# Row sums of x on ScalarE alone, with a new stream order, in a quantised attention and FFN kernel

**Trace summary.** One profiled execution on the slowest core, in us unless ns is written; L12 is line 12 of the kernel. 1 busy time (PEld: TensorE's weight loads), 2 busy tenths in 40 slices (PEclk: granted clock), 3 DMA queues, 4 the chain that ended last, 5 costly groups with the idle time before them and its releaser, 6 DMA issues.

```text
span 210.8 us, 2289 instructions; the slowest of 8 cores (207.0 to 210.8 us)
## 1 busy us (share of the span) xinstructions
PE 118.2 (56%) x714; PEld 85.9 (41%) x714; DVE 159.9 (76%) x221; ACT 150.6 (71%) x238; POOL 129.7 (62%) x90
## 2 busy tenths in 40 slices
PE   5400035534330000000039999699999999999994
PEld 2000025322220000000027777155556989888883
DVE  0257578999999999999889999846998799651111
ACT  2499999999999808997977888779957783600000
POOL 1233476999975101939999689999989996100000
PEclk9999999999999999999999999889999999999999
DMA  4999999999999999999999999599980001111111
GB/s 124 266 322 325 348 351 334 345 339 331 336 367 320 367 345 348 351 334 296 274 376 322 358 331 317 157 291 303 334 351 3 28 25 53 48 52 53 50 50 54
DMA packets 9377, 52.59 MB, mean 249 GB/s; under 512 B 1042, under 2 KB 3090, under 8 KB 3348
## 3 DMA queue, kind: packets, MB, share of 16 engines
q1 hardware_dynamic: 9364, 52.44, 74.3%
HBM read 50.34 MB, written 2.10 MB: 249 GB/s over the span
## 4 chain that ended last, share of the span: by engine, by line
DVE 27%; PE 22%; DMA 21%; ACT 12%; issue 12%; POOL 4%; ACTq 1%; SPq 1%; DVEq 0%; POOLq 0%
PE ps_f L969 10%; PE ps_att L901 10%; DMA ctxo<-c_own 9%; DVE cmx L676 8%; DMA wq<-c_rest 7%; DMA xo<-x_own 5%; DVE ctxo L732 4%; ACT ps_att L541 4%; ACT f_hi L530 3%; DVE wq L741 2%; DVE sqm L681 2%; ACT ps_t L594 2%; DVE dscr L798 2%; POOL dscr L453 2%; PE ps_t L862 2%
## 5 line engine op out<-in xcount | busy, mean ns | idle before, releaser
L862 PE MATMUL ps_t<-ident,nbuf 128*128 128x128 f32 x128 | 23.9, 349 | 37.1 <-POOL nbuf L443 22.6
L969 PE MATMUL ps_f<-f_hi,xnT 128*128 128x256 f16 x256 | 42.9, 273 | 0.2 <-DVE f_lo L836 0.2
L862 PEld LDWEIGHTS ps_t<-ident,nbuf 128*128 128x128 f32 x128 | 19.8, 182 | 42.8 <-POOL nbuf L443 31.5
L969 PE MATMUL ps_f<-f_lo,xnT 128*128 128x256 f16 x128 | 34.9, 273 | 0.0
L901 PE MATMUL ps_att<-wq,xqT 128*128 128x512 bf16 x128 | 31.7, 394 | 1.8 <-DVE xo L773 1.3
L681 DVE TENSOR_REDUCE sqm<-ps_att 128x1 f32<-128x1024 f32 x22 | 26.6, 1215 | 6.3 <-ACT ps_att L541 6.2
L887 PE MATMUL ps_t<-ident,sc 128*128 128x128 f32 x4 | 1.5, 372 | 48.0 <-DVE sc L709 31.4
L969 PEld LDWEIGHTS ps_f<-f_hi,xnT 128*128 128x128 f16 x256 | 25.0, 98 | 3.3 <-issue 0.4
L844 DVE SCALAR_TENSOR_TENSOR xo<-ps_f,sc,xo 128x256 f32<-128x256 f32 x16 | 7.7, 481 | 17.5 <-PE ps_f L969 17.4
L887 PEld LDWEIGHTS ps_t<-ident,sc 128*128 128x128 f32 x4 | 0.6, 158 | 49.0 <-issue 48.4
L901 PEld LDWEIGHTS ps_att<-wq,xqT 128*128 128x128 bf16 x128 | 12.7, 101 | 17.3 <-issue 4.0
(11 more groups left out here) (131 smaller groups left out, 341.7 us busy)
## 6 DMA issues: line engine op xcount, KB each, us to landing
stage<-x_rest SPq DMA_DIRECT2D x8, 1024.0 KB, 17.9
stage<-c_rest SPq DMA_DIRECT2D x8, 1024.0 KB, 13.0
stage<-fac SPq DMA_DIRECT2D x8, 1024.0 KB, 19.7
ctxo<-fac SPq DMA_DIRECT2D x6, 1024.0 KB, 9.0
xo<-x_own SPq DMA_DIRECT2D x4, 1024.0 KB, 11.7
ctxo<-c_own SPq DMA_DIRECT2D x4, 1024.0 KB, 21.5
wq<-x_rest SPq DMA_DIRECT2D x4, 1024.0 KB, 22.5
wq<-c_rest SPq DMA_DIRECT2D x3, 1024.0 KB, 12.9
```

What stands on the lines that cost most here:

```text
L862: last = pe.transpose(dst[:, k * P:(k + 1) * P], src[:, k * P:(k + 1) * P], ident[:, :])
L969: last = pe.matmul(dst, nT[:, t, s, k * P:(k + 1) * P], ff[:, cb, k, :], start=(k == 0 and i == 0), stop=(k == KT - 1 and i == len(parts) ...
```

**Timings so far.**

- time, median of 3 runs: 215.04 us (213.56 to 215.62)
- the profiled execution's own time: 212.68 us
- its span on the slowest core: 210.8 us (all cores 207.0 to 210.8)
- busy: PE, DVE, ACT, POOL: 118.2, 159.9, 150.6, 129.7 us
- DMA: 52.59 MB, mean 249 GB/s
- chain that ended last: DVE 27%, PE 22%, DMA 21%, ACT 12%, issue 12%, POOL 4%

**Reference program.**

```python
def reference(x, ctx, mask, factors, bias):           # x, ctx: 4 x 1024 x 1024; factors: 8 x 1024 x 1024
    n = layernorm(x)
    # both tensors are rounded to fp8 steps, with one scale over the whole tensor
    x = x + (einsum('bmk,bkn->bmn', fp8_quant_dequant(n), fp8_quant_dequant(ctx)) + mask)
    mixed = einsum('btd,rde->bte', layernorm(x), factors) / sqrt(8) + bias
    return x + mixed
# fp8_quant_dequant(a): scale = 448 / max(|a|) over the whole tensor; round a * scale to e4m3; divide by scale
```

**Modification.** The folds on GpSimd are gone, and all row sums of x read 1024 columns on ScalarE. The stream brings the first ctx units earlier and the last x unit later (as the 22nd of 32 units; it was the 19th). The orders of the four engines are written anew around that; of VectorE's, the part about the maxima is shown.

```diff
-STREAM = list('xxxx' + 'xxxc' * 4 + 'c' * 12)
+STREAM = list('xxx' + 'cxx' * 3 + 'xcxx' + 'cxx' * 2 + 'c' * 10)
...
 VECTOR_ORDER = """
...
-    take.1 peak.11 peak.12 take.2 ctx.0 peak.13 peak.14 peak.15 take.3 peak.16 peak.17 take.4 peak.18 ctx.1
-    peak.19 take.5 peak.20 peak.21 take.6 peak.22 ctx.2 peak.23 peak.24 take.7 peak.25 peak.26 peak.27 ctx.3
-    peak.28 peak.29 peak.30 peak.31 xtop.0 ctx.4 xmax.0 xscale.0 ctx.5 ctx.6 ctx.7 ctx.8 ctx.9 roundtop.x4
-    ctx.10 lesstop.x4 ctx.11 roundend.x4 ctx.12 ctx.13 lessend.x4 ctx.14 ctx.15 ctx.16 ctop.0 cscale.0 alpha.0
+    peak.0 keep.0 keep.1 peak.1 peak.2 peak.3 peak.4 peak.5 peak.6 peak.7 ctx.0 peak.8 ctx.1 root.0 peak.9
+    peak.10 peak.11 take.0 peak.12 take.1 peak.13 peak.14 take.2 peak.15 peak.16 ctx.2 ctx.3 take.3 peak.17
+    peak.18 take.4 peak.19 peak.20 ctx.4 peak.21 peak.22 peak.23 peak.24 take.5 peak.25 ctx.5 peak.26 peak.27
+    take.6 peak.28 take.7 peak.29 peak.30 peak.31 xtop.0 xmax.0 xscale.0 ctx.6 ctx.7 ctx.8 ctx.9 ctx.10 ctx.11
+    ctx.12 ctx.13 roundtop.x4 ctx.14 roundend.x4 ctx.15 lessend.x4 ctx.16 lesstop.x4 ctop.0 cscale.0 alpha.0
...
 POOL_ORDER = """
-    fold.1 fold.3 fold.5 fold.7 fold.9 fold.11 xn.0 xn.1 fold.13 xn.2 xn.3 fold.15 mask.0 fold.17 mask.1 fold.19
-    xn.4 mask.2 xn.5 fold.21 fold.23 xn.6 xn.7 mask.4 fold.25 mask.3 fold.27 fold.29 fold.31 mask.5 floor.x0
-    round.x0 less.x0 round.x1 less.x1 round.x2 less.x2 round.x3 less.x3 round.x5 less.x5 round.x6 mask.6 less.x6
-    fours.4 twos.4 fours.5 ones.4 twos.5 fours.6 ones.5 twos.6 fours.7 ones.6 twos.7 fours.8 ones.7 twos.8
-    bias.0 fours.9 twos.9 round.x7 fours.10 less.x7 twos.10 ones.10 ones.9 way.1 bias.1 mask.7 bias.2 bias.3
-    fours.11 twos.11 ones.11 ones.8 bias.4 bias.5 bias.6 fours.12 bias.7 ones.12 way.2 way.3
+    xn.0 xn.1 mask.0 xn.2 xn.3 mask.1 xn.4 mask.2 mask.4 mask.3 xn.5 mask.5 xn.6 xn.7 floor.x0 round.x0 less.x0
+    round.x1 round.x2 less.x1 less.x2 mask.6 mask.7 round.x3 less.x3 round.x5 round.x6 less.x5 fours.4 twos.4
+    less.x6 ones.4 fours.5 twos.5 fours.6 fours.7 ones.5 twos.6 twos.7 fours.8 twos.8 ones.6 bias.0 round.x7
+    ones.7 bias.1 fours.9 twos.9 bias.2 less.x7 fours.10 way.1 fours.11 twos.10 bias.3 twos.11 bias.4 fours.12
+    ones.10 bias.5 ones.9 ones.11 ones.8 bias.6 ones.12 bias.7 way.2 way.3
...
             def row_sum(c):
...
                 src, arrival = x_tile(c)
-                if c in FOLDED:
-                    src, arrival = fold_slot(c), (folded, FOLDED.index(c) + 1)
                 act.wait_ge(*arrival)
                 if c >= 2:
                     act.wait_ge(sum_done, c - 1)
-                act.activation(junk[:, c % 2, 0:H if c in FOLDED else D], src, ACT.Copy, scale=-1.0 / D, accum_out=negm[:, c:c + 1]) \
+                act.activation(junk[:, c % 2, 0:D], src, ACT.Copy, scale=-1.0 / D, accum_out=negm[:, c:c + 1]) \
                     .then_inc(sum_done, 1)
```

More of the change, by code:

```diff
@@ L71 @@
 SCALAR_ORDER = """
[L72 to L76, removed]
@@ L77 @@
-    scale.x3 offset.x3 scale.x5 floor.x1 above.x2 offsetend.x4 floor.x2 above.x3 offset.x5 floor.x3 scale.x6
-    above.x5 floor.x5 offset.x6 scale.x7 above.x6 floor.x6 offset.x7 offsetend.c0 scaleend.c0 offsettop.c0
-    scaletop.c0 scale.c1 offsetend.c1 offsettop.c1 scale.c2 offsettop.c2 offsetend.c2 scale.c3 offsettop.c3
+    sum.0 sum.1 dev.0 dev.1 sum.2 sum.3 dev.2 dev.3 sum.4 dev.4 sum.5 dev.5 sum.6 sum.7 dev.6 dev.7 sum.8 sum.9
+    dev.8 dev.9 sd.0 sum.10 dev.10 sum.11 sum.12 sum.13 dev.11 dev.12 dev.13 sum.14 sum.15 dev.14 sum.16 dev.15
@@ new lines @@
+    dev.16 sum.17 sum.18 sum.19 dev.17 dev.18 dev.19 sum.20 sum.21 dev.20 sum.22 dev.21 sum.23 dev.22 dev.23
+    sum.24 sum.25 dev.24 sum.26 dev.25 sum.27 dev.26 dev.27 sum.28 sum.29 dev.28 sum.30 sum.31 dev.29 dev.30
+    dev.31 sroot.0 scale.x0 scale.x4 offset.x0 scale.x1 scale.x2 offset.x1 offset.x2 above.x1 above.x2 floor.x1
+    floor.x2 scale.x3 offset.x3 above.x3 offsettop.x4 scale.x5 scale.x6 offset.x5 offsetend.x4 above.x5
+    offset.x6 floor.x3 scale.x7 above.x6 floor.x5 floor.x6 offsetend.c0 scaleend.c0 scaletop.c0 offsettop.c0
@@ L80 @@
+    scale.c1 offsetend.c1 offsettop.c1 scale.c2 offset.x7 offsettop.c2 offsetend.c2 scale.c3 offsettop.c3
     offsetend.c3 scale.c4 offsettop.c4 offsetend.c4 scale.c5 offsettop.c5 offsetend.c5 scale.c6 offsettop.c6
-    offsetend.c6 scale.c7 offsettop.c7 offsetend.c7 above.x7 bound.00 floor.x7 square.0 norm.0 square.1 high.0
-    norm.1 square.2 bound.01 high.1 norm.2 square.3 high.2 square.4 norm.3 fhigh.00 fhigh.01 high.3 norm.4
-    square.5 norm.5 high.4 square.6 norm.6 high.5 square.7 bound.10 high.6 norm.7 high.7 bound.11 fhigh.10
+    offsetend.c6 scale.c7 offsettop.c7 offsetend.c7 bound.00 above.x7 floor.x7 square.0 norm.0 square.1 high.0
@@ L84 @@
+    norm.1 square.2 high.1 norm.2 bound.01 square.3 high.2 square.4 norm.3 fhigh.00 fhigh.01 high.3 norm.4
+    square.5 norm.5 high.4 square.6 norm.6 high.5 square.7 high.6 norm.7 bound.10 high.7 bound.11 fhigh.10
     fhigh.11
@@ L86 @@
 VECTOR_ORDER = """
-    keep.0 peak.0 keep.1 peak.1 peak.2 peak.3 peak.4 peak.5 peak.6 peak.7 root.0 peak.8 peak.9 take.0 peak.10
-    take.1 peak.11 peak.12 take.2 ctx.0 peak.13 peak.14 peak.15 take.3 peak.16 peak.17 take.4 peak.18 ctx.1
-    peak.19 take.5 peak.20 peak.21 take.6 peak.22 ctx.2 peak.23 peak.24 take.7 peak.25 peak.26 peak.27 ctx.3
-    peak.28 peak.29 peak.30 peak.31 xtop.0 ctx.4 xmax.0 xscale.0 ctx.5 ctx.6 ctx.7 ctx.8 ctx.9 roundtop.x4
-    ctx.10 lesstop.x4 ctx.11 roundend.x4 ctx.12 ctx.13 lessend.x4 ctx.14 ctx.15 ctx.16 ctop.0 cscale.0 alpha.0
+    peak.0 keep.0 keep.1 peak.1 peak.2 peak.3 peak.4 peak.5 peak.6 peak.7 ctx.0 peak.8 ctx.1 root.0 peak.9
[3 more added lines that the diff above has]
+    ctx.12 ctx.13 roundtop.x4 ctx.14 roundend.x4 ctx.15 lessend.x4 ctx.16 lesstop.x4 ctop.0 cscale.0 alpha.0
     roundend.c0 lessend.c0 roundtop.c0 lesstop.c0 roundend.c1 roundtop.c1 lesstop.c1 lessend.c1 roundtop.c2
@@ L94 @@
     lesstop.c4 lessend.c4 roundtop.c5 roundend.c5 lesstop.c5 lessend.c5 roundtop.c6 roundend.c6 lesstop.c6
[L95 to L98, removed]
@@ L99 @@
-    result.15 result.13 result.11 result.10 result.16 result.14 result.17 result.12
+    lessend.c6 roundtop.c7 roundend.c7 lesstop.c7 lessend.c7 add.0 add.1 inverse.0 add.2 inverse.1 low.0 add.3
+    inverse.2 low.1 add.4 ftop.0 inverse.3 low.2 inverse.4 fscale.0 add.5 flow.00 flow.01 low.3 add.6 inverse.5
+    add.7 low.4 result.00 inverse.6 ranks.13 result.01 low.5 result.02 inverse.7 ranks.14 twos.12 result.03
+    low.6 ranks.15 result.04 low.7 ftop.1 fscale.1 result.05 flow.10 flow.11 result.07 result.06 result.15
@@ L100 @@
+    result.13 result.11 result.10 result.16 result.14 result.17 result.12
 """
 POOL_ORDER = """
-    fold.1 fold.3 fold.5 fold.7 fold.9 fold.11 xn.0 xn.1 fold.13 xn.2 xn.3 fold.15 mask.0 fold.17 mask.1 fold.19
-    xn.4 mask.2 xn.5 fold.21 fold.23 xn.6 xn.7 mask.4 fold.25 mask.3 fold.27 fold.29 fold.31 mask.5 floor.x0
-    round.x0 less.x0 round.x1 less.x1 round.x2 less.x2 round.x3 less.x3 round.x5 less.x5 round.x6 mask.6 less.x6
-    fours.4 twos.4 fours.5 ones.4 twos.5 fours.6 ones.5 twos.6 fours.7 ones.6 twos.7 fours.8 ones.7 twos.8
@@ L108 @@
+    ones.7 bias.1 fours.9 twos.9 bias.2 less.x7 fours.10 way.1 fours.11 twos.10 bias.3 twos.11 bias.4 fours.12
+    ones.10 bias.5 ones.9 ones.11 ones.8 bias.6 ones.12 bias.7 way.2 way.3
 """
 TENSOR_ORDER = """
-    maskrow.0 biasrow.0 xnt.0 xnt.1 xnt.2 xnt.3 xnt.4 xnt.5 xnt.6 xnt.7 xspread.0 cspread.0 suma.0 sumb.0
-    chunkend.0 chunktop.0 suma.1 chunktop.1 chunkend.1 sumb.1 chunktop.2 chunkend.2 suma.2 chunktop.3 chunkend.3
-    sumb.2 chunktop.4 chunkend.4 suma.3 chunktop.5 chunkend.5 sumb.3 chunktop.6 chunkend.6 chunktop.7 chunkend.7
@@ L113 @@
-    product.2 turn.0 product.3 turn.1 product.4 turn.2 product.5 fmax.0 product.6 turn.3 product.7 turn.4
-    second.00 second.01 turn.5 second.02 turn.6 second.03 second.04 turn.7 second.05 fmax.1 second.07 second.06
-    second.15 second.13 second.11 second.10 second.16 second.14 second.17 second.12
+    maskrow.0 biasrow.0 xnt.0 xnt.1 xnt.2 xnt.3 xnt.4 xnt.5 xnt.6 xnt.7 xspread.0 cspread.0 suma.0 sumb.0 suma.1
+    chunktop.0 sumb.1 suma.2 sumb.2 suma.3 sumb.3 chunkend.0 chunkend.1 chunkend.2 chunktop.1 chunktop.2
@@ L116 @@
+    chunkend.3 chunktop.3 chunktop.4 chunkend.4 chunkend.5 chunktop.5 chunktop.6 chunkend.6 chunktop.7
+    chunkend.7 product.2 turn.0 product.3 turn.1 product.4 turn.2 product.5 fmax.0 product.6 turn.3 product.7
+    turn.4 second.00 second.01 turn.5 second.02 turn.6 second.03 second.04 turn.7 second.05 fmax.1 second.07
+    second.06 second.15 second.13 second.11 second.10 second.16 second.14 second.17 second.12
 """
@@ L133 @@
 SUMS_POOL = [int(w.split('.')[1]) for w in at(POOL_ORDER, ('ones',))]
-FOLDED = [int(w.split('.')[1]) for w in at(POOL_ORDER, ('fold',))]
 FOURS = [int(w.split('.')[1]) for w in at(POOL_ORDER, ('fours',))]
@@ L187, in build @@
```

(8 more changed lines are left out.)

**Estimate beforehand.** Saturated DMA and VectorE were taken to bound the stage to about 108 us. Scale of x +3.8 us, partly regained, left +0.5 to +1.5 us at the scale of ctx, GpSimd's delay mostly absorbed: 215.8 us, range 212.8 to 219.0.

**After the run.** Run time went up by 1.6%.

| | before | changed |
|---|---|---|
| median | 214.57 us (213.56 to 215.62, 4 runs) | 217.86 us (217.66 to 218.74, 4 runs) |
| ratio | 1 | 1.0162 (95% interval 1.0122 to 1.0201) |
| profiled execution | 212.68 us | 218.74 us |
| span, median of the eight cores | 208.7 us | 215.0 us |

The change makes the kernel 1.6% slower. The profiled execution of before (212.68 us) is quicker than all four of its timed runs, and that of the changed kernel is the slowest of its four, so the spans differ by 6.3 us where the medians differ by 3.3 us. The stages are read from the profiles, the sizes from the ratios.

What follows compares the result with a forecast made beforehand.

Steps and rivals of the forecast that it cites:

- The step that failed: GpSimd: GpSimd's rounding of x starts at about 87 us instead of 83.4 us; waits absorb most of that.
- the early mask: GpSimd takes the last mask addition early, which takes 2.4 us out of its late stretch.
- the lighter late stretch: Less late work on GpSimd brings the factor sums forward, giving 212.5 us; faster by over 1% had chance 0.27.
- The price of the sums: On ScalarE, 16 row sums become whole, 1.041 us each instead of 0.616 us, adding 6.8 us.
- The scale of x, 3.8 us later: On VectorE, last maximum of x 6.1 us later; without a ctx maximum before it, the scale comes 3.8 us later.
- The scale of ctx, +0.5 to +1.5 us: On VectorE, one ctx unit fewer behind the scale of x and a shorter wait leave +0.5 to +1.5 us.
- the shrunken wait: VectorE's 1.00 us wait for the last ctx half shrinks.

**Why the prediction was right or wrong.**

The main cause of the slower time is the new order of GpSimd behind the rounding of x, not the longer row sums. In the changed kernel GpSimd does 7.3 us of other steps between the first factor sum and the sum of the last factor tile of the first column block (`ones.7`): two rounding steps of x (`less.x6`, `round.x7`), a step of a later tile's sum (`twos.8`) and a bias addition (`bias.0`). That sum ends at 151.2 us instead of 141.2 us. ScalarE waits for it 3.33 us, and TensorE up to 3.25 us behind that. With GpSimd's order from the first factor sum on put back as it was, the ratio fell from 1.0162 to 1.0064; with only that sum and its neighbour moved ahead, to 1.0107; and the order laid on the kernel before made it 4.2% slower. With the folds alone put back, and so the row sums as short as before, the ratio stayed at 1.0183. The other 0.64% is made ahead of the scale of ctx: from there to the end the kernel with GpSimd's order put back takes 101.5 us, the kernel before 101.3 us.

- **The forecast as a whole.** It was 215.8 us with a range of 212.8 to 219.0 us, from a before of 215.04 us: a rise of 0.35%, most likely within 1%. Measured were 217.86 us and a rise of 1.6%. The range, 6.2 us wide, held the time, but "within 1%" was given 0.43 and "slower" only 0.30, and the reason named for the rise was the smaller one. That the time fell into the range is luck as far as GpSimd's part goes: the sum had no term for it.
- **The step that failed: GpSimd.** The prediction said that its later start and the early mask would be absorbed by its 2.77 us wait for the first factor tile and by other waits, and that the lighter late stretch might even help. It asked only when GpSimd starts and how much work it has. It did not follow which of its outputs is waited for first. The first factor sum did start only 3.2 us later, but the wait for its data grew to 3.43 us and absorbed nothing: in the chain of the changed profile the load of that tile begins at 101.2 us, right behind seven ctx reductions of VectorE that follow the scale of x, so it moves when they move. And the reordering added 7.3 us to the output that ScalarE stands at. GpSimd had 20 us less to do and still delivered the one result later. The diff showed the new place of `ones.7`; it was not priced.
- **The price of the sums.** A whole sum was priced at 1.041 us against 0.616 us, 6.8 us in all. It measured 1.04 us, right.
- **The scale of x, 3.8 us later.** This was 6.1 us for the top of x (the longer sums less some waits), less 2.3 us for the ctx reduction that no longer stands between the top and the scale. Two kernels share the changed kernel's steps up to there, the one with GpSimd's late order put back and the one with two sums moved. In them the scale came 5.3 us later (84.5 against 79.2 us, medians of the cores), in the changed kernel's own profile 6.4 us. Both terms were off. The reduction gave back only 1.5 us: the stretch from the top to the scale shrank from 4.6 to 3.1 us, because VectorE now waits 0.63 us for TensorE's spread of the maximum, which the reduction had covered. The top of x came 6.8 us later (81.4 against 74.6 us), and that this is near 6.1 us is in part luck, for the prediction treated ScalarE as the only pace of the stage. Whole sums alone, with the old orders, moved the top by 4.7 us. VectorE had been idle only about 1 us of the 40 us from 40 to 80 us before the change (20.00 and 18.98 us busy in two stretches of 20 us), and the change put two more ctx reductions of 2.2 us ahead of the x top. That this limit exists by itself is shown by the kernel with the folds put back: its sums were as cheap as before, and the x top still came at 82.6 us, with VectorE's own work and two transposes of TensorE as the chain from about 40 us on.
- **The scale of ctx, +0.5 to +1.5 us.** It came 2.0 us later in those two kernels and 3.4 us later in the changed kernel's profile. The part behind the scale of x was right: 2.3 to 3.3 us were to be given back by one reduction fewer and the shrunken wait, and the stretch from the scale of x to the top of ctx shrank from 27.9 to 24.6 us. The error is that of the scale of x, carried on.
- **Why the two losses do not simply add up.** Whole sums alone cost 1.06% on the old orders, and 0.64% with the new stream and orders but GpSimd's old late order. On the same chip these were 214.30 and 213.25 us. So the rearrangement did pay back part of the sums, and the late order of GpSimd then lost more than that.

For the 0.64% that is left, VectorE is the nearer limit. In the two kernels with the changed kernel's steps ahead of the scale of ctx, the chain that ended last is, from 40 us to the top of x, VectorE's work with two transposes of TensorE between, on 14 of the 16 cores; ScalarE is not in it. ScalarE is close behind, though: on a core of the kernel with GpSimd's late order put back it was busy 39.4 us and VectorE 38.0 us of the 40 us from 40 to 80 us. In the changed kernel's own profile the chain goes instead on all eight cores through the load of an x unit (12.5 to 13.9 us) and then through ScalarE's sums and squares. What stays open is how much of this is the new stream, which brings the last x unit three units later, and how much is VectorE's new order: no run changes either alone. The test with the folds put back had waits of ScalarE for the folds in it.

The Trainium skill, "TensorE: Matmul & The Clock Gate", section "Architectural detail: the array is 16× 32×32, not 1× 128×128", says that ScalarE's queue is a strict first-in first-out one. This trace agrees: for 3.33 us ScalarE did nothing at the step that reads the late sum, while two later steps of its order, `square.3` and `high.2` (the square and the copy of tiles of x), stood behind it, although their inputs do not depend on that sum.

**What to carry to other kernels.**

When an engine is relieved and its order is written anew, follow each of its outputs to the step that waits for it, above all where that step sits in front of other work in another engine's order. Total work and start time of the engine do not show this: here GpSimd did 20 us less and delivered the decisive sum 10 us later. When work is shifted from one engine to another in a stage, look at how idle the third engine is in that stage before moving its steps too; VectorE had 1 us of slack in 40 us, and two moved reductions used up more than that.

**What the runs showed that was not expected.**

A wait of TensorE can cost more than its length. In the changed kernel's profile the 16 matmuls that follow TensorE's spread of the factor maximum (`fmax.0`) took 3.62 us on the cores where TensorE had waited 1.18 and 1.68 us ahead of it, 5.30 us where it had waited 2.51 and 2.86 us, and 6.37 us where it had waited 3.25 us. With the folds put back it was alike: 3.62 us after waits of 1.21 and 1.44 us, 5.30 us after 2.19 and 2.27 us. The busy times and the granted clock of the core with 6.37 us (columns: PE, PEld, DVE, ACT, POOL, clock, DMA share, GB/s):

```profile
155.00:157.00 2.00, 0.00 (x0) 0.00 (x0) 1.83 (x4) 1.97 (x5) 1.92 (x3) 0.76 1.01 328
157.00:164.00 7.00, 6.95 (x22) 3.04 (x23) 6.39 (x15) 3.36 (x4) 5.83 (x4) 0.58 0.26 92
164.00:168.00 4.00, 4.00 (x23) 2.15 (x22) 2.37 (x3) 3.39 (x5) 4.00 (x3) 1.00 0.01 4
```

The granted clock fell while TensorE stood idle (0.76 on average from 155 to 157 us) and averaged 0.58 over the 7 us that followed, most of it at the lower level of 1.2 GHz, before it returned to the full 2.4 GHz. This core is the slowest of the profiled execution. On it the late sum thus cost 3.25 us of waiting and another 2.75 us (6.37 less 3.62) of slow matmuls.
